# First feed-forward's unit sums on VectorE in three groups, extra TensorE products in the tail

**Profiler page.** One profiled execution on the slowest core, in us unless ns is written; L12 is line 12 of the kernel. 1 busy time (PEld: TensorE's weight loads), 2 busy tenths in 40 slices (PEclk: granted clock), 3 DMA queues, 4 the chain that ended last, 5 costly groups with the idle time before them and its releaser, 6 DMA issues.

```text
span 444.7 us, 9073 instructions
## 1 busy us (share of the span) xinstructions
PE 391.5 (88%) x3568; PEld 311.3 (70%) x3568; DVE 281.3 (63%) x907; ACT 225.8 (51%) x395; POOL 86.0 (19%) x178
## 2 busy tenths in 40 slices
PE   0699976799999999999999999999999999657896
PEld 0487866557887878877787879677878776535776
DVE  3735664345787958546788677357679683596554
ACT  2557424536665347647555167366663455234441
POOL 4873103104020015031200124040000140400100
PEclk9999999599999999999999999999999999899599
DMA  6811000100000000200000000000000000000000
GB/s 188 213 38 49 2 1 22 47 0 0 4 1 1 1 2 22 71 0 1 2 3 1 0 2 24 24 1 1 2 2 1 1 1 26 0 0 1 0 2 25
DMA packets 16722, 8.77 MB, mean 20 GB/s; under 512 B 4760, under 2 KB 16424, under 8 KB 16552
## 3 DMA queue, kind: packets, MB, share of 16 engines
q1 hardware_dynamic: 16680, 8.19, 6.7%
HBM read 7.14 MB, written 1.05 MB: 18 GB/s over the span
## 4 chain that ended last, share of the span: by engine, by line
PE 66%; DVE 14%; POOL 7%; ACT 7%; issue 4%; DMA 2%; SPq 0%; POOLq 0%; DVEq 0%
PE ps L1236 8%; PE ps L1573 7%; PE ps L1240 7%; PE ps L1237 7%; PE ps L1243 6%; PE ps L1327 5%; PE ps L1380 4%; PE ps L1356 4%; PE ps L1465 3%; PE ps L1414 3%; PE ps L1484 3%; PE ps L1344 3%; DVE b_nrm L882 2%; ACT probs L1124 2%; DMA c_in<-in_ctx_dram 2%
## 5 line engine op out<-in xcount | busy, mean ns | idle before, releaser
L695 POOL TENSOR_TENSOR b_rs<-b_mv,eps 128x4 f32<-128x4 f32 (+1 forms) x13 | 2.6, 200 | 253.2 <-DVE b_mv L876 253.2
L834 DVE TENSOR_SCALAR probs<-probs 120x512 f32<-120x512 f32 x64 | 26.1, 427 | 24.6 <-ACT probs L1124 22.8
L1130 ACT COPY qT<-ps 128x512 f32<-128x512 f32 x32 | 18.7, 585 | 42.2 <-PE ps L1356 42.2
L1573 PE MATMUL ps<-down_w,hid 128*128 128x128 f32 x320 | 40.1, 277 | 0.0
L1573 PEld LDWEIGHTS ps<-down_w,hid 128*128 128x128 f32 x320 | 37.7, 191 | 1.7 <-issue 0.7
L1216 ACT ACTIVATE hid<-ps 128x512 f32<-128x512 f32 (+1 forms) x50 | 25.5, 512 | 18.5 <-PE ps L1240 16.7
L1124 ACT ACTIVATE probs<-ps 120x512 f32<-120x512 f32 x64 | 33.1, 598 | 3.3 <-PE ps L1327 3.3
L1356 PEld LDWEIGHTS ps<-probs,v 120*64 120x64 f32 x512 | 27.9, 137 | 6.7 <-issue 6.7
L1380 PE MATMUL ps<-wo_s,qT 128*128 128x128 f32 x256 | 31.9, 279 | 0.6 <-DVE qT L853 0.6
L1327 PE MATMUL ps<-qT,kT 64*120 64x128 f32 x512 | 32.2, 275 | 0.0
L1380 PEld LDWEIGHTS ps<-wo_s,qT 128*128 128x128 f32 x256 | 29.7, 192 | 2.8 <-DVE qT L853 1.5
(11 more groups left out here) (263 smaller groups left out, 931.4 us busy)
## 6 DMA issues: line engine op xcount, KB each, us to landing
c_in<-in_ctx_dram SPq DMA_DIRECT2D x8, 240.0 KB, 3.2
x_in<-in_x_dram SPq DMA_DIRECT2D x4, 256.0 KB, 3.0
kT<-in_L_xattn_Wkv_dram SPq DMA_DIRECT2D x1, 1024.0 KB, 8.6
hid<-in_L_ffn_w_dram SPq DMA_DIRECT2D x2, 512.0 KB, 5.3
out_dram<-xs SPq DMA_DIRECT2D x3, 256.0 KB, 2.4
kT<-in_L_xattn_Wq_dram SPq DMA_DIRECT2D x1, 512.0 KB, 6.5
wo_s<-in_L_xattn_Wo_dram SPq DMA_DIRECT2D x1, 512.0 KB, 7.5
hid<-in_L_ffn_sfc_dram SPq DMA_DIRECT2D x3, 128.0 KB, 4.7
```

Of the source, the lines that this page charges most:

```text
L834: dve.tensor_scalar(probs[:, c], probs[:, c], EXP_LOW, EXP_HIGH, ALU.max, ALU.min).then_inc(sems["p_ready"], 1)
L1573: last = pe.matmul(bank(name, t)[:, j * D:(j + 1) * D], hid[:, i, b * N:(b + 1) * N], down_w[:, i, :], start=(i == EB and j == 0), stop=(i ...
```

**Timings so far.**

- median of 3 runs: 447.86 us (446.57 to 448.17)
- profiled execution, time / span: 446.42 us / 444.7 us
- PE busy: 391.5 us, 88% of the span
- PEld busy: 311.3 us, 70%
- DVE busy: 281.3 us, 63%
- ACT busy: 225.8 us, 51%
- POOL busy: 86.0 us, 19%
- mean granted clock: 0.969
- chain that ended last: PE 66%, DVE 14%, POOL 7%, ACT 7%, issue 4%, DMA 2%

**Task.**

```python
def _L0_ffn_ref(x, Win, bin_, W1, b1, W2, b2, Wout, bout):
    s = jnp.einsum('btd,dm->btm', x, Win) + bin_          # m: 64
    h = jax.nn.relu(s[..., None] * W1 + b1)               # h: 16 for each m
    g = jnp.einsum('btmh,mh->btm', h, W2) + b2            # the unit sums
    out = jnp.einsum('btm,md->btd', g, Wout) + bout
    return out

x = x + jnp.tanh(g_xattn[0]) * _L0_xattn_ref(_layernorm(x, axis=-1), ctx_1024, ...)
x = x + jnp.tanh(g_ffn[0]) * _L0_ffn_ref(_layernorm(x, axis=-1), ...)
x = x + jnp.tanh(g_xattn[1]) * _L1_xattn_ref(_layernorm(x, axis=-1), ctx_1024, ...)
x = x + jnp.tanh(g_ffn[1]) * _L1_ffn_ref(_layernorm(x, axis=-1), ...)
```

**Patch.** The unit sums of the groups whose second part is interleaved go to VectorE: one `tensor_scalar` and seven `scalar_tensor_tensor` on 128x512, one behind each query product in the common order; both halves of the partitions hold partial sums, and the product after them adds the halves (in the last group the sums stay on TensorE). The copies of query tiles 4 to 7 go from VectorE to ScalarE except in the first group, key tile 0's copy goes to ScalarE, and those of 3 and 4 go to VectorE. `down2` stands behind key product 2 instead of 0. In the tail, `b_warm(n, k)` issues n products of 128x512 into bank k that nobody reads, at eight places, 44 in all.

```diff
--- before.py
+++ after.py
-        STEP_B_BANKS = [("g2", 7), ("down2", 6), ("k1", 5), (("v1", 0), 7), (("xT", 1), 6), (("v1", 1), 5), (("v1", 2), 7),
+        STEP_B_BANKS = [("down2", 6), ("k1", 5), (("v1", 0), 7), (("xT", 1), 6), (("v1", 1), 5), (("v1", 2), 7),
                         ("q1", 6), (("v1", 3), 7)]
...
+        tail_use("g2", 7)
         for name, bk in STEP_B_BANKS:
...
                         ("xt_f32_ready", 1), ("xt_hi_ready", 3), ("c3_hi_ready", 1), ("c3_split", 1), ("c3_gathered", 1),
-                        ("hid_ready", UNITS - 1), ("kmask_ready", 2), ("s1_done", GB), ("max_ready", GB), ("shifted", GB), ("p1_ready", GB),
+                        ("hid_ready", UNITS - 1), ("g2_step", UNITS), ("kmask_ready", 2), ("s1_done", GB), ("max_ready", GB), ("shifted", GB), ("p1_ready", GB),
                         ("sums_ready", GB), ("rsum_ready", 1),
...
             for i in range(PAIRS):
-                yield ("a_q", i)
-            for i in range(4):
-                yield ("b_g2", i)
-            yield from [("a_k", 0), ("b_down2",), ("b_ln3_stats",)]
-            for i in range(1, 5):
-                yield ("a_k", i)
+                yield from [("a_q", i), ("b_sum", i)]
+            yield from [("a_k", 0), ("a_k", 1), ("a_k", 2), ("b_down2",), ("b_ln3_stats",), ("a_k", 3), ("a_k", 4)]
             yield from [("b_k1",), ("b_ln3",), ("a_k", 5), ("a_k", 6), ("a_k", 7), ("b_v1", 0), ("b_turn3",), ("b_kmask",)]
...
-        Q_ON_DVE = (4, 5, 6, 7)
-        K_ON_DVE = (0,)
+        K_ON_DVE = (3, 4)
+
+        def q_on_dve(t, i):
+            return t == 0 and i >= PAIRS // 2
+
...
-            yield from [*[("b_g2", i) for i in range(UNITS // 2)], ("b_down2",),
-                        ("b_ln3_stats",), ("b_k1",), ("b_v1", 0), ("b_ln3",), ("b_turn3",), ("b_v1", 1), ("b_v1", 2), ("b_kmask",), ("b_q1",), ("b_v1", 3)]
+            yield from [*[("b_g2", i) for i in range(UNITS // 2)], ("b_warm", 3, 2), ("b_down2",),
+                        ("b_ln3_stats",), ("b_k1",), ("b_v1", 0), ("b_ln3",), ("b_warm", 15, 2), ("b_turn3",), ("b_v1", 1), ("b_v1", 2), ("b_kmask",), ("b_q1",), ("b_v1", 3),
+                        ("b_warm", 2, 2)]
             yield from [("b_scores", 0), ("b_shift", 0), ("b_exp", 0), ("b_scores", 1), ("b_shift", 1), ("b_exp", 1)]
-            yield from [("b_probs", 0), ("b_scores", 2), ("b_mix", 0), ("b_shift", 2), ("b_probs", 1), ("b_exp", 2), ("b_scores", 3), ("b_mix", 1)]
+            yield from [("b_warm", 11, 7), ("b_probs", 0), ("b_scores", 2), ("b_warm", 3, 7), ("b_mix", 0), ("b_shift", 2), ("b_probs", 1), ("b_exp", 2), ("b_scores", 3), ("b_mix", 1)]
             yield from [("b_merge", 0), ("b_shift", 3), ("b_merge_turn", 0), ("b_probs", 2), ("b_exp", 3), ("b_out1", 0), ("b_ln4_stats", 0)]
-            yield from [("b_mix", 2), ("b_probs", 3), ("b_ln4", 0), ("b_mix", 3), ("b_turn4", 0), ("b_merge", 1), ("b_gate", 0)]
+            yield from [("b_warm", 1, 4), ("b_mix", 2), ("b_probs", 3), ("b_ln4", 0), ("b_warm", 3, 3), ("b_mix", 3), ("b_turn4", 0), ("b_merge", 1)]
+            yield from [("b_warm", 6, 3), ("b_gate", 0)]
             first, second = (half_steps(u) for u in range(2))
...
             def a_q(t, i):
-                if i in Q_ON_DVE:
+                if q_on_dve(t, i):
                     wait_full(dve, ("q", i), t)
...
                 split_turned(t, 0)
+
+            def b_sum(t, i):
+                if i < UNITS - 1:
+                    wait(dve, "hid_ready", t, i + 1)
+                else:
+                    wait_moved(dve, "s2", t)
+                if i == 0:
+                    ins = dve.tensor_scalar(g2[:], hid2[i], fcol[:, 2, i:i + 1], b2col[:, 0:1], ALU.mult, ALU.add)
+                else:
+                    dve.wait_ge(sems["g2_step"], UNITS * t + i)
+                    ins = dve.scalar_tensor_tensor(out=g2[:], in0=hid2[i], scalar=fcol[:, 2, i:i + 1], in1=g2[:],
+                                                   op0=ALU.mult, op1=ALU.add)
+                ins.then_inc(sems["g2_step"], 1)
...
             def a_q(t, i):
-                if i not in Q_ON_DVE:
+                if not q_on_dve(t, i):
                     wait_full(act, ("q", i), t)
...
                     wait_full(act, "g2", t)
-                    act.activation(g2[:], bank("g2"), ACT.Identity, bias=b2col[:, 0:1]).then_inc(moved_of("g2"), 1)
+                    act.activation(g2[:], bank("g2", t), ACT.Identity, bias=b2col[:, 0:1]).then_inc(moved_of("g2", t), 1)
...
                     r = slice(M * (i % 2), M * (i % 2) + M)
-                    last = pe.matmul(bank("g2")[r, :], w2blk[:, i, :], hid2[i], start=(i < 2), stop=(i >= UNITS - 2))
+                    last = pe.matmul(bank("g2", t)[r, :], w2blk[:, i, :], hid2[i], start=(i < 2), stop=(i >= UNITS - 2))
                 if part == UNITS // 2 - 1:
-                    last.then_inc(full_of("g2"), 1)
+                    last.then_inc(full_of("g2", t), 1)
...
             def b_down2(t):
-                wait_moved(pe, "g2", t)
+                if in_tail(t):
+                    wait_moved(pe, "g2", t)
+                else:
+                    pe.wait_ge(sems["g2_step"], UNITS * (t + 1))
                 wait_free(pe, "down2", t)
...
+            def b_warm(t, n, k):
+
+                for i in range(n):
+                    pe.matmul(ps[:, k, :], up4_hi[:, 0:P], up4_hi[:, 0:512], start=True, stop=True)
+
             pe.wait_ge(s_ident, 1)
-            run(pe, {"a_late": a_late, "n_turn": n_turn, "a_q": a_q, "a_k": a_k, "a_v": a_v, "a_scores": a_scores, "a_den":
+            run(pe, {"b_warm": b_warm, "a_late": a_late, "n_turn": n_turn, "a_q": a_q, "a_k": a_k, "a_v": a_v, "a_scores": a_scores, "a_den":
                      a_den, "a_av": a_av, "a_spread": a_spread, "a_wo": a_wo, "a_turn2": a_turn2, "a_s2": a_s2, "b_g2": b_g2,
```

More of the change, by code:

```diff
@@ L1057, in _ @@
             run(dve, {"a_weights": a_weights, "a_late": a_late, "a_late_up2": a_late_up2, "n_norm_stats": n_norm_stats, "n_norm": n_norm, "n_split": n_split, "a_q": a_q, "a_k": a_k, "a_exp": a_exp,
-                      "a_rden": a_rden, "a_spread": a_spread, "b_gate_pick": b_gate_pick, "a_x1": a_x1, "a_ln2": a_ln2, "a_turn2": a_turn2, "b_down2":
+                      "a_rden": a_rden, "a_spread": a_spread, "b_gate_pick": b_gate_pick, "a_x1": a_x1, "a_ln2": a_ln2, "a_turn2": a_turn2, "b_sum": b_sum, "b_down2":
                       b_down2, "a_c3": a_c3, "b_ln3_stats": b_ln3_stats, "b_ln3": b_ln3, "b_turn3": b_turn3, "b_v1": b_v1, "b_shift": b_shift, "b_scores": b_scores, "b_probs":
```

**Predicted.** TensorE, busy almost without a break, was taken to set the time in the long stretches; 447.9 less 9.6 us there and 3.8 us in the tail gave 434.5 us, range 431 to 439.5.

**Effect.** Faster: a run takes 3.1% less time than it did.

The changed kernel takes 434.0 us (median of 4 runs, 431.72 to 434.44) against 447.64 us before (4 runs): the ratio is 0.969, with a 95% interval of 0.9665 to 0.9716, or about 13.6 us gained. The spans of the two profiled executions differ by 444.7 - 432.3 = 12.4 us.

The account below looks back on a forecast made before the run.

Parts of the forecast that it names:

- The freed block: Long stretches: unit sums leave TensorE in three groups, 3.59 us each, 10.8 us in all, all on the path.
- VectorE hides the sums: Long stretches: eight VectorE multiply-adds, 0.7 us each, 5.6 us, end near 189, before TensorE reaches the second product near 190.
- The cover of the third layer norm: Second product to normalised rows, 6.05 us: two fewer products fill it, 0.4 us new wait per group, 1.2 us in all.
- The sum for the stretches: Three long stretches: 10.8 us from the sums less 1.2 us of new waits leaves 9.6 us gained.
- The tail: After the stretches: extra products nearly fill TensorE's waits and keep the clock at its upper level, 3.8 us gained.
- VectorE's gating chain: Tail near 413 to 422: takes back half of what about 9 us of half-clock work saves at full clock, leaving 2.2 us.
- The other places: Tail: half-clock pieces after the other waits give some 2 us.
- products that overrun their waits: Tail: extra products longer than the waits they fill cost 0.4 us.
- the wait of 1.80 us ahead of the gate's product: Tail, before 412.81: after it TensorE runs dense at half clock; extra products nearly fill it and should keep the clock up.
- The way to the other side: VectorE and ScalarE finish late, 10.8 us returns as waits, extra products overrun, clock falls, 2 us; near 450 us; slower 0.02.

**Why the prediction was right, and which of its terms were off.**

The forecast was 434.5 us and the kernel took 434.0 us. The main cause is what was forecast: in the long stretches TensorE has no slack, and the change takes a block of work off it that VectorE does beside it. With the same block issued on TensorE once more, unread, the kernel took 445.73 us; with the sums moved and no extra products it took 438.71 us against 447.6 to 448.0 us before. The rest, 4.6 to 4.9 us, is TensorE's clock in the tail: the kernel before with the extra products alone took 443.11 us. That the forecast came within 0.5 us is in part luck: the stretches gave 0.45 us less than forecast and the tail 0.8 us more, and inside both sums misses cancel again.

**The freed block.** It was priced at 3.59 us a group, from its first product to the next one, 10.8 us in all. Put back, it cost 3.80 us a group: 3.58 us of its own, and about 0.1 us each in starting and in leaving it. The term was 0.2 us a group too small.

**VectorE hides the sums.** That held, but with much less room than was said. Each sum was estimated at 0.7 us, eight in 5.6 us, ending about 1 us ahead of need. The trace has 0.54 us for the first and 0.75 us for each of the others, with about 0.1 us between one and the next, where each waits for the one before: 6.54 us. In the second and third stretch they end 0.17 and 0.19 us ahead of the product that reads them (its weight load starts 0.04 us after them in the second); only in the first is there room, 3.5 us. With seven of the eight cut to 16 columns the kernel took 433.5 us, the same within its interval. The row of 0.75 us for this kind of operation was there to be taken as it stood.

**The cover of the third layer norm.** The second feed-forward product had to stand two products later, so that fewer products fill the time until its normalised rows come. A new wait of 0.4 us a group was counted; it is 0.72 us in the trace. Moving the product back (with the sums cut short) brought 0.92 us a group by the trace, which would be 2.8 us in three groups, and 2.15 us in all by the medians. From the start of the product to the end of the normalised rows 6.27 us pass, where 6.05 us were taken; TensorE is busy in 5.62 us up to the turn, and 0.06 us pass from the last row to it. The step that fell short was taking the normalising at its old 1.37 us: it now takes 1.70 us, its four parts 0.53 us in the median (the product itself is 0.11 us shorter). In the kernel before, the two parts ahead of GpSimd's head masking took 0.34 us each and the two beside it 0.41 and 0.53 us; now the masking starts 0.06 us ahead of the normalising instead of in its middle. That the masking is the cause is read from these rows; no run took it away. On this, SBUF — State Buffer (section "Who interferes with whom") in the Trainium skill says that VectorE, in those of its modes that use two ports, and GpSimd share a pair of ports which whoever issues first holds for its whole instruction while the other stands. The trace agrees as far as VectorE goes, with 0.53 against 0.35 us; GpSimd's five masking operations after the first took 2.17 us beside it and 2.18 us before, and no run here shows which port it is.

**The sum for the stretches.** 9.6 us was forecast, 3.2 a group; measured are 3.05, 3.00 and 3.10 us. The block (3.8) less what the new order and the copies cost (0.8, most of it the wait) gives 3.0 us. Two misses nearly cancel.

**The tail.** Forecast 3.8 us, measured 4.6. Filling the waits was said to keep the clock at its upper level, and it does: 1.00 where it was 0.50 from 415 to 420 us. Between the gate's product (first product of the experts' gating) and the dispatch turn (the transposes that its result feeds), 4.5 us were to be saved at full clock and half of them taken back by VectorE's gating chain, 2.2 us in all. The trace has 9.37 us before and 7.02 us after, of which 1.40 us is now a wait for VectorE: 3.75 us saved, 1.40 us taken back, 2.35 us gained. Both terms were too large, and their difference fits. The other places give 0.74 + 0.43 + 1.15 = 2.3 us against 2. The term that was off most is the 0.4 us for products that overrun their waits. Behind four of the eight places a wait is left (0.52, 0.21, 0.89 and 0.40 us), and only the two products ahead of the first scores may run over: the scores start 0.77 us after the last value product (378.91 to 379.68), in the second stretch 0.54 us after it (197.92 to 198.45 in the same trace), so by 0.2 us, which the 0.74 us already contain.

**What the 2.35 us hang on.** The forecast put them down to the wait of 1.80 us ahead of the gate's product. With the six products there left out, the same work took 8.29 us, the clock fell to about 0.5 and the kernel took 434.9 us: this wait is worth 1.27 us. The products in the seven other waits add nothing to this piece, since with the sums moved and all eight waits unfilled it took 8.30 us. The other 1.08 us come from the moment at which the clock fell: in the kernel before ahead of the gate's product (0.64 us), in these two kernels behind it (0.41 us). For this moment the forecast had no term; it took the slow stretch of one trace as given. TensorE: Matmul & The Clock Gate (Part 1) in the Trainium skill says that the clock has two levels and that the moment of the change is not tied to the kernel's start. The traces agree: with the same order in the tail and no extra products, the tail from the unit sums on took 72.25 us in the kernel before and 436.3 - 364.69 = 71.6 us with the sums moved.

The way to the other side, that VectorE and ScalarE finish late in every group, did not come: the copies of queries and keys kept up, and the sums beat the reader by 0.17 us.

**What to carry to other kernels.**

Where one engine is busy without a break, the worth of moving a block off it is the block's length with its restarts, less what the new order uncovers; look for the reader of the result and for the chain that starts there, since the new wait appears behind it. When work moves earlier against other engines' work, see which instructions now run side by side. In a tail that is full of waits, filler products in front of the waits can hold the clock up: 44 of them gave 4.6 to 4.9 us here. Price them against more than one trace, since the moment at which the clock falls differs from kernel to kernel (8.30 against 9.37 us for the same work), and look for the engine whose chain takes over the limit, here VectorE with 1.40 us. The places were not tried one by one, but for the one ahead of the gate's product.

**What the runs showed of the hardware that was not expected.**

- One unfilled TensorE wait of 1.80 us, with the granted clock at 1.00 in the windows ahead of it, was followed by a clock of 0.53 in the window from 405 to 410 us, in which TensorE was busy for 5.00 of 5 us; with six products of 128x512 in that wait it stayed at 1.00.
- A `scalar_tensor_tensor` of 128x512 in float32 took 0.75 us whether its second input came from SBUF (the unit sums) or one input came from PSUM (the residual), and 0.235 us with 16 columns. By these two times a column costs about 1 ns and some 0.22 us are fixed, an estimate. In a chain in which each waits for the one before, 0.1 us comes on top of each.
- `tensor_scalar` of 128x128 on VectorE took 0.53 us beside GpSimd's head masking and 0.35 us without it, while the five masking operations after the first took 2.17 us with more of it beside them and 2.18 us with less.
